# Odd batches of a streamed matrix issued by ScalarE instead of SyncE

### Which function is being tuned?

```python
def _L0_gnn_ref(x, adjacency, W, b):        # x: 8192 x 128, adjacency: 8192 x 8192, both f32
    a_hat = adjacency + jnp.eye(adjacency.shape[0], dtype=adjacency.dtype)
    dinv = jnp.sum(a_hat, axis=1) ** (-0.5)
    a_norm = dinv[:, None] * a_hat * dinv[None, :]
    support = x @ W.T + b
    return a_norm @ support

x = _layernorm(x + _L0_gnn_ref(x, adj, L0_gnn_W, L0_gnn_b), axis=-1)
```

### What was edited?

The stream's loads are put into a helper that takes the issuing engine. SyncE issues only the even batches. ScalarE issues batches 1 and 3 before its first tile; from then on, after the second tile of batch j, it issues batch j + 3 if that is odd, with the same three waits ahead of it. The small loads and the own block stay on SyncE.

```diff
+        def load_batch(eng, b):
+            if b >= CRING:
+                eng.wait_ge(found, (b - CRING + 1) * B)
+                eng.wait_ge(own_added, added(b - CRING))
+                eng.wait_ge(c_counted, b - CRING + 1)
+            eng.dma_start(c_ring[:, b % CRING],
+                          own_t[b * B * P:(b + 1) * B * P].rearrange("(p k) i -> p k i", k=B))\
+               .then_inc(c_in[b % CRING], 16)
+
         @block.sync
         def _(sp):
             for b in range(BATCHES):
-                if b >= CRING:
-                    sp.wait_ge(found, (b - CRING + 1) * B)
-                    sp.wait_ge(own_added, added(b - CRING))
-                    sp.wait_ge(c_counted, b - CRING + 1)
-                sp.dma_start(c_ring[:, b % CRING],
-                             own_t[b * B * P:(b + 1) * B * P].rearrange("(p k) i -> p k i", k=B))\
-                  .then_inc(c_in[b % CRING], 16)
+                if b % 2 == 0:
+                    load_batch(sp, b)
...
         @block.scalar
         def _(act):
+            for b in range(1, CRING, 2):
+                load_batch(act, b)
             for k in range(TILES):
...
                 nc.scalar.activation(junk[:, k % 2], c_tile(k), ACT.Abs, accum_out=col_abs[:, k:k + 1])\
                   .then_inc(found, 1)
+                b = k // B + CRING - 1
+                if k % B == B - 1 and b % 2 and CRING <= b < BATCHES:
+                    load_batch(act, b)
```

### What does the profiler show before the change?

How to read it: one execution, slowest core, us unless ns; L and a number is a source line. 1 busy time by engine, 2 the same in 40 slices (tenths; PEclk the granted TensorE clock), 3 DMA queues, 4 the chain that set the end, 5 groups by cost and what they waited for, 6 DMA issues and landing times.

```text
span 314.2 us, 3228 instructions; the slowest of 8 cores (307.8 to 314.2 us)
## 1 busy us (share of the span) xinstructions
PE 168.0 (53%) x860; PEld 159.1 (51%) x860; DVE 164.4 (52%) x237; ACT 131.0 (42%) x244; POOL 100.2 (32%) x109
## 2 busy tenths in 40 slices
PE   1550676969695998746444270717254341505650
PEld 0550676969695998635444270617254341404540
DVE  6850757987777995596433343333315143334442
ACT  0760555564555850463433343333324143334431
POOL 8930000000000488744461715343342606000012
PEclk9999999999999999969685967766586955576576
DMA  7999999999999999999999999999999999999702
GB/s 211 303 274 304 307 309 352 309 323 327 323 336 313 300 319 313 333 320 335 317 341 338 337 326 330 329 326 354 321 313 324 331 340 333 325 346 320 323 4 67
DMA packets 16919, 96.27 MB, mean 306 GB/s; under 512 B 1776, under 2 KB 4080, under 8 KB 6768
## 3 DMA queue, kind: packets, MB, share of 16 engines
q0 software_dynamic: 9360, 61.27, 58.4%
q1 hardware_dynamic: 7536, 34.74, 34.8%
HBM read 96.40 MB, written 0.52 MB: 308 GB/s over the span
## 4 chain that ended last, share of the span: by engine, by line
DMA 70%; PE 9%; issue 8%; DVE 5%; ACT 3%; POOL 2%; SPq 1%; POOLq 1%; DVEq 0%; ACTq 0%
DMA a_ring<-rest,row_at 45%; DMA c_ring<-own_t 25%; PE ps_idx L690 3%; PE ps_out L742 2%; POOL a_ring L346 2%; DVE a_ring L507 2%; ACT junk L398 2%; ACT a_ring L408 1%; PE ps_out L695 1%; PE ps_turn L726 1%; DVE group_hot L473 1%; PE ps_sup L736 1%; DVE own_sum L488 1%; DVE group_hot L465 0%; POOLq L76 0%
## 5 line engine op out<-in xcount | busy, mean ns | idle before, releaser
L568 DVE TENSOR_REDUCE parts<-a_ring 128x1 f32<-128x960 f32 (+1 forms) x52 | 58.9, 1136 | 95.9 <-DMA a_ring<-rest,row_at 89.2
L408 ACT ACTIVATE a_ring<-a_ring 128x1120 f32<-128x1120 f32 (+1 forms) x52 | 58.3, 1122 | 101.1 <-DMA a_ring<-rest,row_at 101.1
L398 ACT ACTIVATE junk<-c_ring 128x1024 bf16<-128x1024 f32 x56 | 58.7, 1049 | 45.8 <-DMA c_ring<-own_t 45.8
L695 PE MATMUL ps_out<-one,c_ring 128*128 128x1 f32 x224 | 51.3, 351 | 32.3 <-DMA c_ring<-own_t 32.3
L695 PEld LDWEIGHTS ps_out<-one,c_ring 128*128 128x128 f32 x224 | 50.3, 330 | 33.2 <-issue 33.2
L488 DVE TENSOR_TENSOR own_sum<-own_sum,c_ring 128x1536 f32<-128x1536 f32 x28 | 49.1, 1754 | 27.5 <-DMA c_ring<-own_t 26.6
L335 POOL DMA_INDIRECT t_ring<-own_t,row_at x13 | 14.7, 1130 | 151.2 <-DVE row_at L482 87.6
L346 POOL DMA_INDIRECT a_ring<-rest,row_at x52 | 55.7, 1070 | 19.6 <-issue 14.6
L742 PE MATMUL ps_out<-support,t_ring 128*128 128x128 f32 x208 | 44.7, 405 | 3.7 <-DVE support L585 3.7
L742 PEld LDWEIGHTS ps_out<-support,t_ring 128*128 128x128 f32 x208 | 43.7, 319 | 5.2 <-issue 5.2
L756 PE MATMUL ps_sup<-w_t_sb,x_t 128*128 128x128 f32 x26 | 9.2, 455 | 43.5 <-ACT x_t L415 43.5
(11 more groups left out here) (87 smaller groups left out, 131.2 us busy)
## 6 DMA issues: line engine op xcount, KB each, us to landing
c_ring<-own_t SPq DMA_DIRECT2D x28, 1024.0 KB, 12.1
own_block<-own_cols SPq DMA_DIRECT2D x4, 1024.0 KB, 14.6
a_ring<-rest,row_at POOLq DMA_INDIRECT x52, 33.3
base<-x_own SPq DMA_DIRECT2D x1, 512.0 KB, 15.0
out<-base SPq DMA_DIRECT2D x4, 128.0 KB, 1.9
t_ring<-own_t,row_at POOLq DMA_INDIRECT x13, 29.7
w_t_sb<-w_t SPq DMA_DIRECT2D x1, 64.0 KB, 8.7
bias<-b SPq DMA_DIRECT2D x1, 64.0 KB, 9.7
```

Of the source, the lines that this page charges most:

```text
L398: nc.scalar.activation(junk[:, k % 2], c_tile(k), ACT.Abs, accum_out=col_abs[:, k:k + 1])\
L408: nc.scalar.activation(share, share, ACT.Copy, accum_out=parts[:, g, H + h:H + h + 1])\
L568: nc.vector.tensor_reduce(parts[:, g, h:h + 1], a_part(g, h)[:, START[h]:START[h] + V_COLS[h]], AX_X, ALU.add)\
L695: done = nc.tensor.matmul(ps_own_deg[:, r:r + 1], tile[:, r * P:(r + 1) * P], one[:], start=False, stop=last and r == tiles[-1])
```

### How long did it take before?

| what | value |
|---|---|
| time, median of 3 runs | 312.14 us (311.46 to 312.36) |
| profiled execution, its slowest core's span | 314.2 us (cores: 307.8 to 314.2) |
| TensorE matmul / VectorE / ScalarE / GpSimd busy | 53% / 52% / 42% / 32% of the span |
| moved by DMA | 96.27 MB, 306 GB/s in the mean |
| GpSimd's DMA queue (gathers) | 61.27 MB |
| SyncE's DMA queue (stream and the rest) | 34.74 MB |
| stream: first issue, last issue | 1.1 us, 106.6 us |

### What did the forecast say?

The prediction took DMA transfers to bound the kernel where the change acts; bytes stay the same and late odd loads leave small bubbles, about +0.5 us, giving 312.6 us, range 309.8 to 316.5 us.

### Did it help?

The kernel now needs 1.6% more time.

The kernel took 316.73 us (median of 4 runs, 315.37 to 318.46) where the kernel before took 312.25 (median of 4, 311.46 to 312.67): ratio 1.0155, 95% interval 1.011 to 1.020, slower by 4.5 us. In every execution with both numbers the time is the slowest core's span plus 1.6 us. The profile of before is of an execution whose slowest span, 314.2 us, is longer than that of the timed ones, so the two profiles' spans (314.2 and 315.0 us) lie closer together than the times; the stretches are what to compare.

A forecast was written before the change was run, and what follows sets the result against it.

The forecast's parts named there:

- transfers bound the kernel: Between 14 and 97 us: the sixteen DMA engines are busy 97 to 100%, moving 307, then 325 GB/s.
- an idle stretch of the DMA moves the end one for one: Any idle DMA time delays the kernel's end by as much, since gathers fill the engines afterwards.
- the odd loads leave late, one landing behind: Stream: ScalarE issues odd loads after the next batch's second tile, up to about 3 us later than SyncE would.
- the cost of two queues side by side: Stream: batches land in pairs, starts mostly hidden, small bubbles left; about +0.5 us.
- land in pairs: Stream: with two queues served side by side, batches land two together, 6.5 us apart; ScalarE reads a pair in 4.2 us.
- the start of the next pair to be mostly hidden behind transfers still queued: Stream: the next pair is issued with about 2 us of transfers still queued, mostly hiding a transfer's start.
- a bubble of 0 to 0.3 us in some ten pairs, about +0.5 us: Stream: DMA idle allowed per pair, four of the pairs covered by own-block loads; about +0.5 us in all.
- The strongest way to be faster: 14 to 50 us: two queues reach 325 instead of 307 GB/s, saving 2.0 us, end 310.1; faster by over 0.3%: 0.25.

The follow-up runs named there:

- The two parts alone: Two runs against the kernel before: only the first four batches shared, 1.0052 (315.58 us); ScalarE issuing odd batches only from batch 5 on, 1.0053 (315.25 us).

### Why was the prediction wrong?

The prediction was 312.6 us (309.8 to 316.5); the kernel took 316.73, slower by 1.55%.

**The main cause.** The second queue makes the DMA engines idle in two stretches early in the stream. Between 14 and 50 us their share falls from 0.964 to 0.864 in the mean of the eight cores, 36 x 0.10 = 3.6 us, and on the page's core from 0.97 to 0.84, 4.7 us; the kernel lost 4.5. The first stretch (14 to 26 us, 1.1 us in the mean) comes from sharing the first four 1 MB batches: batches 0 and 1 move side by side, the first lands at 11.5 in place of 7.2 us on the page's core, and all that waits for it is issued later. With only the first four batches shared the kernel took 1.0052 of the time before. The second (34 to 46 us, 2.4 us in the mean) comes from the two queues in the stream together with the small loads (weights, bias and x) in SyncE's queue: x goes in 1024 packets of 512 B, and between 26 and 32 us on the page's core ScalarE's queue moved 1.50 MB while SyncE's moved 0.35 with more packets, so that batch 6, issued at 20.6 us behind them, reached ScalarE at 42.6. With ScalarE issuing the odd batches only from batch 5 on the kernel took 1.0053. With x in 4 KB packets that second stretch is gone (share 0.99 between 34 and 46 us, against 0.79): two queues from batch 5 on took 0.9924 (0.9900 to 0.9949), one queue 0.9898 (0.9856 to 0.9939), intervals that overlap, and sharing the first four as well brought it to 1.0009: without small packets the change still costs 1.1%, most of it by the first four batches.

**That transfers bound the kernel here** was right. That an idle stretch of the DMA moves the end one for one fits only in size, and the close agreement of 4.7 with 4.5 us is in part luck. From the start to 120 us the cores moved 302.4 GB/s in the mean with the change. That is 1.3 us' worth less than the 305.6 in the profile of before, an execution longer than the timed ones, and 3.3 us' worth less than the 310.9 with one queue and the odd loads late, which took the time of the kernel before. With x in 4 KB packets and one queue the share of 14 to 50 us rose by 0.026, 0.9 us, while the time fell by 1.0%, about 3 us.

**That the odd loads leave late, one landing behind,** was right as a fact (batch 9 left at 43.0 us, and at 31.2 where ScalarE issued it as early as it could, each on the slowest core), but it was not what costs. One queue with the same lateness took 0.9999 (0.9968 to 1.0030), and two queues with the odd loads issued earlier took 1.0164; in that last run ScalarE also stops for the other readers of its batch, so it does not set the lateness apart alone.

**The step that failed** was the cost of two queues side by side. Loads were expected to land in pairs, the start of the next pair to be mostly hidden behind transfers still queued, and "a bubble of 0 to 0.3 us in some ten pairs, about +0.5 us" to be left; the change cost 4.5 us. Batches did land in groups (between 50 and 97 us on the page's core ScalarE waited seven times for twelve batches, twelve times before), but the bubble was put in every pair of the stream and sized on a steady state. Between 50 and 97 us, where the stream is steady, two queues keep the engines busy 0.995 of the time in the mean of the cores, 1.000 before, which is 0.2 us. The loss lay at the start, where the first landing, paired with another, is 4.3 us later on the page's core and only the first four batches are queued, and behind the small loads, which the prediction left out of its sum. The profile of before had them: 4080 of its 16919 packets are under 2 KB.

**The strongest way to be faster**, 325 GB/s from 14 to 50 us by two queues, did not come: 276 GB/s in the mean of the cores, 308 before. The Trainium skill says on the page "DMA: Bandwidth & Descriptors", section "Issuing engines are not separate DMA queues", that starting transfers on several engines saves only the time to start them. This case's trace agrees: between 26 and 32 us the two queues' shares of the same sixteen engines add up to 98.7%, and in the kernel before SyncE spent 28 x 0.33 = 9 us on issuing and 64.6 us on waiting for ScalarE to free a buffer.

**What stays open.** The two parts alone sum to 1.05%, the whole change cost 1.55%; the intervals allow either a plain sum or a cost of both together. The DMA shares of 14 to 50 us, from one execution each, speak for the second: the parts alone lower it by 0.026 and 0.042, the whole change by 0.100. How much time the small packets cost two queues beyond what they cost one is open too: the second queue costs 1.55% with them and 1.1% without, and the intervals overlap. That they make the second stretch is shown by the DMA share and not by the time.

### What carries over to other kernels?

Where the DMA engines are already busy nearly all the time, as here at 0.96, do not expect a second issuing queue to move more: here the rate of 14 to 50 us fell from 308 to 276 GB/s. Loads on two queues land side by side, so that the first one, on which the next issues wait, can land later (11.5 in place of 7.2 us here). Before loads are spread over queues, look for small packets in one of them: here the queue with 512 B packets moved 0.35 MB beside the other's 1.50, and the batch issued behind them took 22.0 us to its first reader, against 12.8 on the other queue. A cost that is expected of "every round" of a ring should be looked for first where the ring starts, where little is queued yet.

### What did the runs show of the hardware that was not expected?

- Loading x's 512 KB in packets of 4 KB in place of 512 B gave 1.0% with one queue (308.00 against 311.77 us) although x is 0.5 of 96 MB. The DMA share of 14 to 50 us rose from 0.964 to 0.990 in the mean of the cores, and the rate of 50 to 97 us from 326 to 341 GB/s; why the later stretch gains as well, these runs do not show.
- With the change, the queues in the window of 20 to 24 us (below: packets, MB, share of 16 engines) moved 0.71 MB, 177 GB/s. ScalarE's batch 5 was issued at 18.5 us and had one packet served by 24. The 512 B packets of x are not what held it back: with x in 4 KB packets the same core's ScalarE queue again had one packet in that window, its batch 5 issued at 18.7. The other seven cores had 12 to 67 packets there with the change. What the cause is stays open.

```profile
q1 hardware_dynamic: 400, 0.70, 47.9%
q10 hardware_dynamic: 1, 0.01, 0.5%
```
